# Turn, generated groups and denominators placed elsewhere in an attention loop, loads of the front staged, row maxima between half projections

**Profiler page.** How to read it: one execution, slowest core, us unless ns; L and a number is a source line. 1 busy time by engine, 2 the same in 40 slices (tenths; PEclk the granted TensorE clock), 3 DMA queues, 4 the chain that set the end, 5 groups by cost and what they waited for, 6 DMA issues and landing times.

```text
span 872.5 us, 11056 instructions
## 1 busy us (share of the span) xinstructions
PE 767.6 (88%) x3904; PEld 425.5 (49%) x3904; DVE 563.6 (65%) x658; ACT 505.5 (58%) x845; POOL 138.8 (16%) x123
## 2 busy tenths in 40 slices
PE   8699989989699898997998888989999789887994
PEld 4576323333233333332333234877787567565772
DVE  4268657767578587675888121646566765878864
ACT  4253657757567576675777565445556564556552
POOL 6147511011110110000004001551202001100110
PEclk9889879999899899998999586999999899999998
DMA  6593623540824337143013021221000000000001
GB/s 172 167 284 129 150 45 125 112 109 22 202 72 106 68 119 143 57 126 70 9 23 104 2 67 31 64 70 48 1 1 1 1 1 1 24 1 1 25 1 48
DMA packets 41558, 61.09 MB, mean 70 GB/s; under 512 B 23328, under 2 KB 25248, under 8 KB 37984
## 3 DMA queue, kind: packets, MB, share of 16 engines
q1 hardware_dynamic: 41504, 60.39, 26.1%
HBM read 43.20 MB, written 15.34 MB: 67 GB/s over the span
## 4 chain that ended last, share of the span: by engine, by line
PE 53%; DVE 18%; SPq 7%; ACT 7%; DMA 6%; issue 5%; POOL 3%; ACTq 0%; DVEq 0%; POOLq 0%
PE ps L1605 10%; PE ps L1589 10%; DVE neg_max L1229 8%; PE ps L336 8%; PE ps L337 7%; PE ps L338 7%; DMA den<-d_l 5%; PE ps L1550 4%; SPq L563 3%; ACT probs L981 2%; PE ps L1569 2%; DVE std L1306 1%; SPq L536 1%; PE ps L1662 1%; DMA q_st<-max_parts 1%
## 5 line engine op out<-in xcount | busy, mean ns | idle before, releaser
L1229 DVE TENSOR_REDUCE neg_max<-ps 128x1 f32<-128x1024 f32 x256 | 302.0, 1218 | 92.2 <-PE ps L1550 92.2
L981 ACT ACTIVATE probs<-ps 128x512 f32<-128x512 f32 x512 | 271.7, 602 | 127.4 <-PE ps L1589 126.4
L1589 PE MATMUL ps<-q_st,k_st 50*128 50x512 f32 x384 | 156.8, 494 | 11.6 <-ACT probs L981 6.6
L1605 PE MATMUL ps<-probs,v_aug 128*17 128x512 f32 x1024 | 150.1, 661 | 0.7 <-ACT probs L981 0.7
L1550 PE MATMUL ps<-k_st,q_st 48*128 48x512 f32 x384 | 127.6, 454 | 17.7 <-DVE neg_max L1229 17.4
L1589 PEld LDWEIGHTS ps<-q_st,k_st 50*128 50x128 f32 x384 | 68.0, 202 | 152.9 <-ACT probs L981 113.0
L1550 PEld LDWEIGHTS ps<-k_st,q_st 48*128 48x128 f32 x384 | 60.4, 195 | 31.4 <-DVE neg_max L1229 28.0
L336 PE MATMUL ps<-up_hi,n_hi 128*128 128x512 f32 x128 | 56.6, 442 | 4.1 <-DVE ht L1366 4.1
L336 PE MATMUL ps<-n_hi,ffn_hi 128*128 128x512 f32 x128 | 55.4, 433 | 0.9 <-issue 0.8
L1344 DVE TENSOR_TENSOR gf<-act_sb,ps 128x512 f32<-128x512 f32 x32 | 21.9, 684 | 47.1 <-ACT act_sb L1068 46.8
L337 PE MATMUL ps<-up_hi,n_lo 128*128 128x512 f32 x128 | 52.0, 406 | 0.0
(11 more groups left out here) (187 smaller groups left out, 1154.7 us busy)
## 6 DMA issues: line engine op xcount, KB each, us to landing
hyp_w<-in_hyp SPq DMA_DIRECT2D x16, 1024.0 KB, 5.4
d_qk<-qk_sb SPq DMA_DIRECT2D x32, 256.0 KB, 2.8
q_st<-d_qk SPq DMA_DIRECT2D x30, 128.0 KB, 5.8
k_st<-d_qk SPq DMA_DIRECT2D x30, 128.0 KB, 7.8
unit_raw<-in_ffn SPq DMA_DIRECT2D x8, 384.0 KB, 7.5
x_t<-in_x SPq DMA_DIRECT2D x4, 512.0 KB, 9.2
d_o<-av_sb SPq DMA_DIRECT2D x64, 32.0 KB
d_r<-den_inv SPq DMA_DIRECT2D x32, 64.0 KB, 1.9
```

Source lines behind the costliest of these rows:

```text
L981: nc.scalar.activation(probs[:, score_slot(m)], ps[:, ST_BANK + m % 3, :], ACT.Exp, scale=SCALE).then_inc(exp_done, 1)
L1229: nc.vector.tensor_reduce(neg_max[:, u % 2, col:col + 1], ps[:, bank:bank + 2, :].rearrange("p h x -> p (h x)"), axis=AX.X, op=ALU.max, ne ...
L1589: nc.tensor.matmul(ps[:, ST_BANK + m % 3, :], k_st[slot][to, key:key + P], q_st[slot][to, at:at + CH], start=True, stop=True).then_inc(st_ ...
L1605: last = nc.tensor.matmul(ps[32 * j:32 * j + HD + 1, AV_BANK, :], v_aug[:, quad // NQ * KT + kt, quad % NQ * JH + j, :], probs[:, score_sl ...
```

**Starting point.**

| what | before |
|---|---|
| median of three executions | 881.49 us |
| the profiled execution | 874.26 us, span 872.5 us |
| TensorE / VectorE / ScalarE / GpSimd busy | 767.6 / 563.6 / 505.5 / 138.8 us |
| front, first matmul to first row | 2.57 to 53.6 us |
| mean of one row maximum (256) / one exponential (512) | 1218 / 602 ns |
| a generated group's load, 1 MB: issue to landing | 5.4 us |
| a stack's q load, 128 KB: issue to landing (6 of q and 6 of k per stack) | 5.8 us |
| GpSimd's three operations on the ternary weights, ahead of the third stack's ones | 77.9 to 94.2 us |
| ones of the third stack set | 100.6 us |

**Reference program.**

```python
def _ada_rmsnorm(x, t, gamma_w, beta_w):
    gamma = (t @ gamma_w.T)[:, None, :]
    beta = (t @ beta_w.T)[:, None, :]
    return gamma * _rmsnorm(x) + beta

def _attention(x, W_q, W_k, W_v, W_o):           # 16 heads of 16
    q = split(x @ W_q.T); k = split(x @ W_k.T); v = split(x @ W_v.T)
    attn = softmax(scale * einsum('bnqd,bnkd->bnqk', q, k), axis=-1)
    return merge(einsum('bnqk,bnkd->bnqd', attn, v)) @ W_o.T

x = x + a_alpha * _attention(_ada_rmsnorm(x, t, ...), W_q, W_k, W_v, W_o)
x = x + f_alpha * _swiglu(_ada_rmsnorm(x, t, ...), gate_w, hidden_w, out_w, out_b)
x = layernorm_with_target_bias(x, t)             # L1
x = x + ternary_mlp(x, t)                        # L2
# L3: an adapter with weights that t generates
dWd = ((t @ Wdd.T + bdd) * 0.1).reshape(B, BN, D)
dWu = ((t @ Wdu.T + bdu) * 0.1).reshape(B, D, BN)
x = x + relu(x @ (Wd + dWd).T + bd) @ (Wu + dWu).T + bu
```

**Patch.** The turn is placed after the second row of the next unit, generated groups after rows 7 and 11, and both are issued at the start of a step instead of at its end. The denominators of a quad are loaded ahead of the next unit's maxima and inverted at row 13 instead of 9. SyncE waits until the maxima have landed before it issues the next bulk loads. In the front x and w1 are loaded in stages, w1 is split in two halves (the columns of q and k that the first quads need, then the rest), the projections of v for the first two chunks come ahead of the second half of q and k, and four more buffers keep q and k parts. The two first group loads move behind the third stack's load. The first rows alternate with half projections instead of pairs of rows with whole ones.

```diff
         groups = [n for n in range(HGROUPS) if HYP_HOST[n] == u]
         for row in range(UROWS):
             items.append(("row", u, row))
-            if row == 0 and u:
+            if row == 1 and u:
                 items.append(("turn", u - 1))
-            for n, after in zip(groups, (7, 12)):
+            for n, after in zip(groups, (7, 11)):
                 if row == after:
                     items.append(("hyp", n))
     items.append(("turn", UNITS - 1))
...
     out, at = [items[:LEAD]], LEAD
     for g in range(STEPS):
         start, rows = at, 0
-        while at < len(items) and (rows < 2 or items[at][0] != "row"):
+        while at < len(items) and rows < 2:
             rows += items[at][0] == "row"
             at += 1
         out.append(items[start:at])
...
-        jobs = ([("q", c, m) for ms in ((0, 2), (1, 3)) for c in (0, 1) for m in ms]
+        W_AT = (0, 2, 1, 3)
+        jobs = ([("q", c, m) for c in (0, 1) for m in (0, 2)]
                 + [("v", c, h) for c in (0, 1) for h in range(2)]
+                + [("q", c, m) for c in (0, 1) for m in (1, 3)]
                 + [("q", c, m) for ms in ((0, 2), (1, 3)) for c in (2, 3) for m in ms]
                 + [("v", c, h) for c in (2, 3) for h in range(2)])
...
-                sp.dma_start(x_t[:, :, cs(0)], x_v[:, :, cs(0)]).then_inc(x_loaded[0], 16)
+                def load_x(c):
+                    sp.dma_start(x_t[:, :, cs(c)], x_v[:, :, cs(c)]).then_inc(x_loaded[c], 16)
+                load_x(0)
                 sp.dma_start(condw[:, 0:2 * D], condw_in[:, 0:2 * D]).then_inc(cond_loaded, 16)
                 sp.dma_start(cond[:], cond_in).then_inc(cond_loaded, 16)
-                sp.dma_start(w1_raw[:], w1_in).then_inc(w1_loaded, 16)
-                sp.dma_start(x_t[:, :, cs(1)], x_v[:, :, cs(1)]).then_inc(x_loaded[1], 16)
+                sp.wait_ge(x_loaded[0], 16)
+                load_x(1)
+                sp.dma_start(w1_raw[:, :, 0:D], w1_in[:, :, 0:D]).then_inc(w1_loaded[0], 16)
+                sp.wait_ge(x_loaded[1], 16)
+                sp.dma_start(w1_raw[:, :, D:], w1_in[:, :, D:]).then_inc(w1_loaded[1], 16)
+                load_x(2)
                 sp.dma_start(condw[:, 2 * D:], condw_in[:, 2 * D:]).then_inc(rest_loaded, 16)
+                load_x(3)
                 sp.dma_start(ident32[:], ident_in).then_inc(ident_loaded, 16)
-                for c in range(2, NCH):
-                    sp.dma_start(x_t[:, :, cs(c)], x_v[:, :, cs(c)]).then_inc(x_loaded[c], 16)
                 sp.dma_start(vecs[:], vecs_in).then_inc(vecs_loaded, 16)
                 sp.dma_start(wo_raw[:], wo_in).then_inc(wo_loaded, 16)
-                sp.wait_ge(ones_set, 4)
+                sp.wait_ge(ones_set, 2)
                 for n in range(4):
                     first_stack(n, 0)
                     first_stack(n, 1)
-                for n in range(4):
+                sp.dma_start(down[:], down_in).then_inc(down_loaded, 16)
+                for n in range(12):
                     store_parts(n)
-                sp.dma_start(down[:], down_in).then_inc(down_loaded, 16)
-                for n in range(4, 8):
-                    store_parts(n)
-                load_stack(1)
-                for n in range(8, 12):
-                    store_parts(n)
+                    if n == 8:
+                        sp.wait_ge(ones_set, 4)
+                        load_stack(1)
...
                 load_neg(0)
                 for n in range(12, 16):
                     store_parts(n)
+                sp.wait_ge(neg_loaded, 32)
...
+                sp.wait_ge(ones_set, 6)
+                load_stack(2)
                 for n in range(2):
                     load_group(n)
-                sp.wait_ge(ones_set, 6)
-                load_stack(2)
                 load_unit(0)
                 for u in range(UNITS):
                     if u:
                         store_av(u - 1)
+                    if u % 2 == 0 and u >= 2:
+                        load_denominators((u - 2) // 2)
+                    if u + 1 < UNITS:
+                        load_neg(u + 1)
                     if u % 2 == 1 and u >= 3:
                         store_denominators((u - 3) // 2)
                     if u + 1 < UNITS:
-                        load_neg(u + 1)
+                        sp.wait_ge(neg_loaded, 32 * (u + 2))
...
                         load_unit(u)
-                    if u % 2 == 0 and u >= 2:
-                        load_denominators((u - 2) // 2)
                     if u == HYP_HOST[HGROUPS - 1]:
...
                 for n in range(8, 16):
                     low_of_qk(n)
+                    if n == 8:
+                        for m in range(4, 8):
+                            pool.wait_ge(qk_kept(m), PARTS_INC)
+                        pool.wait_ge(qk_lo, 9)
+                        set_ones(1)
                 pool.wait_ge(tern_step, 2)
                 nc.gpsimd.tensor_scalar(down[:], down[:], wmean[:, 2:3], MAGIC,
...
                 nc.scalar.activation(rooted[:], eps[:, 0:1], ACT.Sqrt).then_inc(table_loaded, 1)
                 square1(0)
                 root1(0)
-                act.wait_ge(w1_loaded, 16)
-                first = [w[:, :, 0:2 * D].rearrange("p k (a m x) -> p k a m x", a=2, m=2)[:, :, :, 0]
-                         for w in (w1_hi, w1_raw)]
-                nc.scalar.copy(*first).then_inc(w_hi_done, 1)
                 square1(1)
+                root1(1)
+                act.wait_ge(w1_loaded[0], 16)
+                nc.scalar.copy(w1_hi[:, :, 0:D], w1_raw[:, :, 0:D]).then_inc(w_hi_done, 1)
                 high_of_h(0)
...
                 high_of_h(1)
-                for n in range(4):
+                for n in range(2):
                     high_of_qk(n)
+                act.wait_ge(w1_loaded[1], 16)
+                nc.scalar.copy(w1_hi[:, :, D:], w1_raw[:, :, D:]).then_inc(w_hi_done, 1)
...
+                for n in range(4):
+                    copy_v(n)
                 high_of_h(2)
...
                 for g in range(STEPS):
                     for item in plan[g + 1]:
                         if item[0] == "hyp":
-                            after_score[JH * (g + 2) + 1] = item[1]
+                            after_score[JH * (g + 1) + 3] = item[1]
                 for m in range(JH * STEPS):
                     exponential(m)
                     u = m // (JH * KT)
...
                 for n, item in enumerate(items):
                     if item[0] == "row":
                         maximum(n, item[1], item[2])
-                        if item[2] == 9 and item[1] >= 4 and item[1] % 2 == 0:
+                        if item[2] == 13 and item[1] >= 4 and item[1] % 2 == 0:
                             invert(item[1] // 2 - 2)
                         if item[2] == UROWS - 1:
                             split_maxima(item[1])
...
+                    rows = [item for item in items_now if item[0] == "row"]
                     for item in items_now:
-                        n = seq[item]
-                        if item[0] == "row":
-                            for half in range(2):
-                                for m in scores_now[:1 if (rows, half) != (1, 1) else 0]:
-                                    score(m)
-                                    scores_now.remove(m)
-                                max_row(n, item[1], item[2], half)
-                            rows += 1
-                        elif item[0] == "turn":
-                            turn_maxima(n, item[1])
-                        else:
-                            generate(n, item[1])
+                        if item[0] == "turn":
+                            turn_maxima(seq[item], item[1])
+                        elif item[0] == "hyp":
+                            generate(seq[item], item[1])
+                    for place in range(4):
+                        if scores_now and place < 3:
+                            score(scores_now.pop(0))
+                        if rows:
+                            _, u, row = rows[place // 2]
+                            max_row(seq["row", u, row], u, row, place % 2)
                     for m in scores_now:
                         score(m)
+                def prefill(items_now, between):
+                    for item in items_now:
+                        if item[0] == "turn":
+                            turn_maxima(seq[item], item[1])
+                        else:
+                            for half in range(2):
+                                max_row(seq[item], item[1], item[2], half)
+                        for project, n, part in between[:1]:
+                            project(n, part)
+                        between = between[1:]
...
-                pe.wait_ge(w_lo_done, 2)
+                pe.wait_ge(w_lo_done, 1)
                 for n in range(4):
                     project_qk(n)
...
+                pe.wait_ge(w_lo_done, 2)
+                project_v(0)
```

(183 more changed lines are left out.)

63 lines of the change are left out of this document (29 added, 34 removed).

**After the run.** Faster: a run takes 1.4% less time than it did.

The changed kernel takes 867.28 us (median of four executions, 864.98 to 869.00), the kernel before 880.81 us on the same chip: a ratio of 0.9857 with a 95% interval of 0.9808 to 0.9905, 12.6 us less by the ratio. That is less than half of the 29 us that were forecast.

A forecast was written before the change was run, and what follows sets the result against it. The prediction took TensorE to set the attention loop's pace, broken mainly by the inversion of the denominators. Its terms, 20 + 5 + 3 + 1 = 29 us off 881.5, gave 852 us, 8 times in 10 between 838 and 868.

The forecast's parts named there:

- the front: Ahead of the loop: projections fill the 6.3 us statistics wait, first rows start about 9 us sooner; only 1 us credited.
- late maxima of unit 1: Strongest way to no gain: maxima queue 20 us more behind 4 MB of loads, half clock follows; 878 us (within 1%: 0.08).
- the term of 8 us for the groups: In the front: two 1 MB group loads now stand ahead of unit 1's maxima and cost about 8 us.
- the denominators: In the attention loop: earlier loading and later inversion replace VectorE's 22.1 us of waits with some 25 us slack; 20 us credited.
- turn and groups: In the loop: later turn and groups behind value matmuls cut waits of 6.4 and 10.8 us; 5 and 3 us credited.

**Why the forecast of 852 us was right in direction and wrong in size.**

**Main cause of the shortfall.** The loop gained 42.2 us by the traces, and 31.6 us of it were lost ahead of the loop, where TensorE ran at half its clock. In the changed kernel TensorE finishes its first projections at about 45.8 us and then waits 4.9 us for VectorE's sum over the ternary weights. VectorE starts that sum at 48.36 us, right behind the low parts of q and k, for which it had waited 2.49 us for ScalarE's casts, and takes 2.28 us for it; the weights' load, 6.6 us from its issue at 41.2 us, lands hardly earlier. The granted clock falls from 1.0 to 0.50 (1.2 of 2.4 GHz), and stays there from 51 to past 118 us while the profile shows hardly any idle time of TensorE (busy 65.68 of 67 us). The rows among the projections with the items up to the first value matmul take 71.3 us, 33.6 more than before. With that wait filled by useless matmuls the clock stayed at 1.0 there, the first value matmul came at 96.1 us instead of 122.9 (91.3 before the change), and the kernel took 845.08 us; with the wait left as it is and the old order of two rows and a whole projection put back, the clock came back within 4 us of the first row and one execution took 849.97 us. A kernel with the same wait and the same order as the change, but two loads placed elsewhere, shows 0.50 there again (868.23 us, one execution). It took both: idle time that drops the clock, and an order in which it doesn't come back. With one or the other put right the kernel took 845 or 850 us instead of 867.

The Trainium skill, "TensorE: Matmul & The Clock Gate", Part 1, says that the default state is throttled and that activity releases the throttle. The trace agrees for the old order (back within 4 us of the first row) and not for the alternation, in which the profile shows TensorE busy at 0.50 for 67 us.

**The step that failed: the front.** The forecast let the first rows start 9 us sooner, took 8 us off for two group loads ahead of the maxima of unit 1, and credited 1 us. Measured by the traces, the front lost 31.6 us. (a) The wait for the statistics did shrink, from 7.2 to 3.2 us in total, but the first row came only 2.0 us sooner. It depends on the sum over the ternary weights, which stands last in VectorE's order ahead of the rows, and that sum started at 48.36 us after the change and at 48.90 before it, when TensorE still had projections until 53 us; the forecast looked at TensorE's wait for the statistics and not at the chain that the first row hangs on. (b) It counted rows between half projections as free. With the wait filled, and so at full clock but for its end, the stretch from the first row to the first value matmul still took 43.2 us, against 37.7 before the change: a pair of rows that read different partition halves runs side by side, and a single row doesn't. At half clock two rows together took 1.16 us and one row alone 1.15. The Trainium skill, "TensorEngine Tiling (Array Packing)", Tiling Modes, states that different tiles can work in parallel; these numbers agree. (c) It gave the half clock only to a stall in the loop, as a rival, and not to a wait in the front; this is the largest of the three, 26.8 of the 31.6 us by the first value matmul with the wait filled.

That the median, 867.28 us, lies inside the forecast range of 838 to 868 us is luck: the loop gained 42.2 us where 28 were credited, and the front lost 31.6 where 1 was credited.

**The rival that was forecast, late maxima of unit 1, is real but was hidden.** In the change as it stands unit 1 starts so late that nothing waits for them. With the clock restored TensorE waited 8.0 us. The group loads are only a small part of what makes them late: with these put back in front of the third stack the load landed 3.6 us faster, but TensorE still waited 6.8 us, and the time fell from 845.08 to 841.80 us only, within the intervals. The load of the maxima is issued at 114 us in both, behind the third stack, which waits for GpSimd. So the term of 8 us for the groups was too big. That the third stack's place in SyncE's order makes the load late is read from the traces; no run moved the load ahead of it.

**Right: the denominators.** The forecast said that VectorE's 22.1 us of waiting for their load starve TensorE, that loading them ahead of the bulk loads and inverting them four rows later removes this, and credited 20 us. With this alone VectorE's wait was gone, TensorE's wait for the maxima fell from 23.5 to 6.2 us, and the kernel took 850.06 us, a ratio of 0.9638 (0.9557 to 0.9719): 25 to 39 us by the ratio, 22.8 in the loop's length by the traces. The mechanism held, and the term was rather small.

**Mis-sized: turn and groups.** Credited 8 us; with all parts of the loop, SyncE's wait for the maxima among them, the loop is 16.4 us shorter than with the denominators alone (405.0 against 421.4), and the kernel took 835.51 us, a ratio of 0.9495. In the whole change the turn's wait went from 6.4 to 1.7 us, as forecast; the groups' wait only changed its releaser, from VectorE (10.8 us) to ScalarE's copy (11.6 us), so the 3 us credited for it are not seen there. The steady pace rose as well, from a median of 143 to 150 matmuls in 25 us at full clock, and the runs don't split that further.

**What stays open.** Why the alternation holds half the clock isn't shown. It is the same set of matmuls in another order, the profile shows hardly a gap in it, and the same order kept full clock from 53 to 88 us when it began there. The profile models where a matmul ends, so short gaps inside the busy time aren't ruled out. That the old order brings the clock back rests on one execution, and on the kernel before, where the clock came back among projections behind a wait of 6.29 us. The run with the old order put back both the pairs of rows and the whole projections, so which of the two matters isn't split.

**What to carry to other kernels.**

When a wait in front of a dense stretch of TensorE is only a few us long, price the stretch behind it at half the clock before crediting the wait as small: here 4.9 us were followed by 67 us at half clock, while 6.29 us before the change were followed by about 6 us of it. Fill the wait, or move the work that ends it. Keep pairs of matmuls that read different partition halves together: here two rows took 1.16 us side by side, and one alone 1.15. Moving loads in one fixed queue changes who waits for the last one issued: follow each of them to what it releases, not only to the wait that the change is to fill.

**What the runs showed that was not expected.**

The clock of a stretch depended on how it began: the order of rows and half projections ran at 0.50 for 67 us after 4.9 us of idle time, and at 0.99 in the mean for 41 us when that time was filled. And 4.9 us of idle time cost about 22 us of the kernel's time (867.28 to 845.08 us), although the matmuls that filled it moved the first row back by 1.3 us.
